# Two-layer cross-attention on one core: first bf16 parts on VectorE, the identity cast behind the first norm, seven steps of products of ones taken out

### Which function is being tuned?

```python
# layer 0
q = _ln(x, g_sa, b_sa)
q = q + _mha(q, q, q, sa_wq, sa_wk, sa_wv, sa_wo)          # 16 heads of 8
q = _ln(q, g_qca, b_qca)
k, v = _ln(ctx, g_kca, b_kca), _ln(ctx, g_vca, b_vca)
q = q + _mha(q, k, v, ca_wq, ca_wk, ca_wv, ca_wo)
h = _ln(q, g_out, b_out)
x = q + relu(h @ ffn_w1.T + ffn_b1) @ ffn_w2.T + ffn_b2
# layer 1, 2 heads of 64
x = x + _mha(x, x, sa_wq, sa_wk, sa_wv, sa_wo)
x = x + _swiglu(x, samlp_wg, samlp_wu, samlp_wd)
x = x + _mha(x, ctx, ca_wq, ca_wk, ca_wv, ca_wo)
x = x + _swiglu(x, camlp_wg, camlp_wu, camlp_wd)
```

### What does the change do?

Three things. The second and third bf16 part of the first sequence's projections are made by VectorE right after the rest, not by GpSimd. VectorE's cast of the identity to bf16 and the two small operations on it move from ahead of the first norm into the step that scales the context's weights. Seven of the 23 steps K are taken out, all seven from the first run of K in TensorE's order; every other letter keeps its place.

```diff
-WARM = 23
+WARM = 16
     "PE": (
-        "KKKKKKKKKKKKCKKCKKGGCKGKGCKDKKKKGGDGDAAG...
+        "KKKKKCKKCKKGGCKGKGCKDKKKKGGDGDAAG...
...
             def split(kind, b):        # GpSimd
+                if (kind, b) == ("ps", 0):
+                    return
                 n, c, out = SPLIT_NO[kind, b], CHAIN_OF[kind, b], part[kind]
...
             nc.vector.memset(q_stack["self"][:]...bitcast(fp32), 0.0).then_inc(stacks_set["self"], 1)
-            dve.wait_ge(const_loaded, 16)
-            nc.vector.tensor_copy(ident16[:, :], ident).then_inc(ident_set, 1)
-            nc.vector.tensor_reduce(neg_rows[:, :], ident.rearrange("p (e r) -> p e r", e=2)[:, :, NEG_ROWS],
-                                    mybir.AxisListType.XY, ALU.add, negate=True).then_inc(keep_set, 1)
-            dve.wait_ge(keep_set, 1)
-            nc.vector.tensor_scalar(keep[:, :], neg_rows[:, :], 1.0, None, ALU.add).then_inc(keep_set, 1)
...
             def ctx_weights(_):        # VectorE
+                dve.wait_ge(const_loaded, 16)
+                nc.vector.tensor_copy(ident16[:, :], ident).then_inc(ident_set, 1)
+                nc.vector.tensor_reduce(neg_rows[:, :], ident.rearrange("p (e r) -> p e r", e=2)[:, :, NEG_ROWS],
+                                        mybir.AxisListType.XY, ALU.add, negate=True).then_inc(keep_set, 1)
+                dve.wait_ge(keep_set, 1)
+                nc.vector.tensor_scalar(keep[:, :], neg_rows[:, :], 1.0, None, ALU.add).then_inc(keep_set, 1)
                 dve.wait_ge(w_second_loaded, 16)
...
                     nc.vector.tensor_tensor(rest[c][:, cols], ps[:, bank(kind, b), cols], part[kind][:, 0, :], ALU.subtract)\
                         .then_inc(less_made[c], 1)
+                if (kind, b) == ("ps", 0):
+                    dve.wait_ge(less_made[c], 1)
+                    nc.vector.tensor_copy(part[kind][:, 1, :], rest[c][:, :]).then_inc(part_made[c], 1)
+                    dve.wait_ge(part_made[c], 1)
+                    nc.vector.tensor_tensor(part[kind][:, 2, :], rest[c][:, :], part[kind][:, 1, :], ALU.subtract)\
+                        .then_inc(part_made[c], 1)
```

More of the change, by code:

```diff
@@ L219 @@
     "PE": (
[L220 to L227, removed]
+        "KKKKKCKKCKKGGCKGKGCKDKKKKGGDGDAAGAADAADAADAEAEAGAEEADEAAEWAEEWAAWEAEWEEGAWEEWGAEEDAAGWAGWADCAADCAAGC"
+        "EAECAEAEDAWEAEACWAEEAGAAGEEWAEEDWEAAWAEEAGAAEWAWAGWAGCAACCAACAEAEGAEAEGAEAEAWAEACEAGEAAEWAEEAGAWEAEA"
+        "WAEAEGAAEEAWAEAEGAWEAAWAEEAGAEAEAEAWAEEAWGEAAEWEAAEGAEAEWAAEEWGEEAAWAEAECAEAECAAECEAWEAAWACWAAEEWAAE"
+        "WCAWEAAECAWEEAACEAAEWAEAECLACEAAELCCAEEAWLAEAWCAEAELAECAWWEAAELLAEEAWAEEAALAEEAWACEAAEWAEEAWLAEEWAEE"
+        "ALEAAEWALEAAEWLCEAAEWACEAWAECEAAECWALWAEAELEAAECAWAEAEWLCAAWACEAAECWAEAELCAWEAAELAEEACAWCEEAAWLLAECA"
+        "ECLALEEAAWCAEAELAALEAEWAEAELAWEAAEWAALAEAEALEAAWAEEAWAELEEAAWALAAEELLEAAEWALWAEAELCEAAEWACAEAECAEAEW"
+        "EEAWCEAAEWAEAELLACEAEAWAEAECAWEEACEEAWWEELEELWEELEEWWLWLCYYCYLCYCLCYLCYLCYLZYZZYYZLYLYZLZYZLZYZYZLZL"
+        "ZYLZLZYZYLYYZLYZZYZZYZYZYZLZYYZZZ"
     ),
```

### What did one profiled run look like?

The page is one execution under the profiler, slowest core; times in us unless marked ns, Lnnn a source line. Parts: engine busy times, 40 slices in busy tenths (PEclk is TensorE's granted clock), DMA queues, the critical chain, the costliest instruction groups (busy, mean ns, idle before and its releaser), DMA issues.

```text
span 325.0 us, 6735 instructions
## 1 busy us (share of the span) xinstructions
PE 310.2 (95%) x2450; PEld 180.8 (56%) x2450; DVE 244.4 (75%) x499; ACT 225.2 (69%) x489; POOL 68.2 (21%) x227
## 2 busy tenths in 40 slices
PE   8789999989899999999999999999999998999996
PEld 5545455444544555545555455455555756756684
DVE  8469679769888888898897997999842648466534
ACT  3337767648678766887965796858878558569680
POOL 9224322622322222323221413222110000000000
PEclk9999999999999999999999999999999999999999
DMA  5285137441200000031000301000000000000000
GB/s 146 66 218 119 44 83 268 123 122 41 75 8 11 3 2 0 10 89 50 1 4 2 105 2 48 2 16 3 3 0 2 0 2 0 0 2 1 2 16 33
DMA packets 17025, 14.02 MB, mean 43 GB/s; under 512 B 1888, under 2 KB 16096, under 8 KB 16864
## 3 DMA queue, kind: packets, MB, share of 16 engines
q1 hardware_dynamic: 15984, 13.06, 14.6%
q10 hardware_dynamic: 1008, 0.52, 0.6%
HBM read 4.92 MB, written 0.52 MB: 17 GB/s over the span
## 4 chain that ended last, share of the span: by engine, by line
PE 78%; DVE 13%; ACT 3%; issue 2%; DMA 2%; ACTq 1%; POOL 0%; DVEq 0%
PE ps L1094 13%; PE ps L1052 8%; PE ps L1077 6%; PE ps L1264 5%; DVE neg_max L845 4%; PE ps L1272 4%; PE ps L1281 4%; PE ps L1250 4%; PE ps L1073 3%; PE ps L1214 3%; PE ps L979 3%; PE ps L1151 3%; PE ps L1111 3%; PE ps L1234 3%; PE ps L1121 2%
## 5 line engine op out<-in xcount | busy, mean ns | idle before, releaser
L845 DVE TENSOR_REDUCE neg_max<-ps 128x1 f32<-128x512 f32 (+1 forms) x192 | 125.6, 685 | 18.9 <-PE ps L1077 9.5
L675 ACT ACTIVATE probs_t<-ps 128x512 f32<-128x512 f32 x192 | 106.8, 598 | 32.0 <-PE ps L1052 30.4
L1077 PE MATMUL ps<-k_stack_cross,q_stack_cross 64*128 64x512 bf16 x128 | 40.8, 383 | 1.0 <-DVE neg_max L845 0.6
L583 POOL TENSOR_TENSOR neg_part<-neg_max,zeros 128x4 bf16<-128x4 f32 (+1 forms) x48 | 10.6, 221 | 144.8 <-DVE neg_max L845 144.8
L1052 PE MATMUL ps<-q_stack_cross,k_stack_cross 64*128 64x256 bf16 x256 | 38.7, 273 | 0.2 <-DVE q_stack_cross L828 0.2
L1094 PE MATMUL ps<-probs_t,v_ones_cross 128*32 128x256 f32 x512 | 34.0, 385 | 0.4 <-DVE heads L857 0.2
L893 DVE TENSOR_REDUCE b_neg<-ps 128x1 f32<-128x512 f32 (+1 forms) x24 | 15.4, 684 | 8.7 <-PE ps L1214 8.7
L1073 PE MATMUL ps<-k_stack_self,q_stack_self 64*128 64x256 bf16 x128 | 21.6, 273 | 0.3 <-DVE neg_max L845 0.2
L1052 PEld LDWEIGHTS ps<-q_stack_cross,k_stack_cross 64*128 64x128 bf16 x256 | 13.8, 94 | 14.3 <-issue 4.5
L1094 PEld LDWEIGHTS ps<-probs_t,v_ones_cross 128*32 128x32 f32 x512 | 13.9, 109 | 13.1 <-issue 6.1
L1077 PEld LDWEIGHTS ps<-k_stack_cross,q_stack_cross 64*128 64x128 bf16 x128 | 11.3, 93 | 17.2 <-DVE neg_max L845 9.4
(11 more groups left out here) (201 smaller groups left out, 593.7 us busy)
## 6 DMA issues: line engine op xcount, KB each, us to landing
k_stack_cross<-part_pc SPq DMA_DIRECT2D x24, 128.0 KB, 2.4
weights<-w_all SPq DMA_DIRECT2D x1, 1920.0 KB, 8.4
q_stack_self<-part_ps SPq DMA_DIRECT2D x24, 64.0 KB, 2.0
q_stack_cross<-part_qs SPq DMA_DIRECT2D x24, 64.0 KB, 2.0
k_stack_self<-part_ps SPq DMA_DIRECT2D x18, 64.0 KB, 2.0
c_in<-ctx_t SPq DMA_DIRECT2D x4, 256.0 KB, 3.6
weights<-w_all SPq DMA_DIRECT2D x1, 704.0 KB, 5.2
out_t<-b_out_cross SPq DMA_DIRECT2D x4, 128.0 KB, 1.8
```

Of the source, the lines that this page charges most:

```text
L675: nc.scalar.activation(probs_t[:, n // UNIT % 3, n % UNIT, :, :], ps[:, 2 + n % 2, :].rearrange("p (t q) -> p t q", t=2), ACT.Exp, scale=D ...
L845: nc.vector.tensor_reduce(out, src, AX, ALU.max, negate=True).then_inc(ring_done, 1)
L1077: last = mm(ps[:, i % 2, :], q_stack[u][half(h), b % 2, h // 2, p * P:(p + 1) * P], k_stack[u][half(h), b % 2, h // 2, :], start=True, sto ...
```

### What were the times without the change?

| | before |
|---|---|
| device time, median of 3 | 328.19 us (326.9, 328.19, 328.55) |
| profiled execution, its own time | 326.79 us |
| profiled execution, span | 325.0 us |
| TensorE busy | 310.2 us, 95% |
| VectorE busy | 244.4 us, 75% |
| ScalarE busy | 225.2 us, 69% |
| GpSimd busy | 68.2 us, 21% |
| granted TensorE clock, mean | 1.00 |

### What happened to the run time?

Run time stayed within half a per cent, down by 0.31%.

The changed kernel takes 326.67 us (median of 22, 326.13 to 328.03) against 327.71 us of before in the same executions (median of 22, 326.90 to 328.55): ratio 0.9969, 95% interval 0.9958 to 0.998. That is 1.04 us, or 0.3%.

The account below looks back on a forecast made before the run. A serial chain in the first 20 us was taken as the bound. Earlier norm and centring, not fully additive, gave 1.1 us, parts nothing, 0.1 us given back: 328.19 to 327.1 us, range 325.6 to 328.7.

Parts of the forecast that it names:

- the stretch: First 20 us, before the steady loop: bound by a serial chain whose shift reaches the end undiminished; 1.0 to 1.1 us.
- the leading products delay the first centring: TensorE's start: 24 products of ones kept it until 5.19 us; with 14 fewer, centring starts up to 1.3 us earlier.
- the first projection carries 1.1 us to the end: Behind the context's landing at 6.8 us: projection can start near 8.5 instead of 9.60, 1.1 us in all.
- the moved cast and the earlier norm: VectorE before the first norm: the cast, 3.25 us, delayed the norm's product; moved behind the norm, 0.7 us saved.
- The forecast's way to the slower side: TensorE idle before first centring: clock rises later, early products about twice as long, 329.9 us; slower by over 0.5%: 0.08.
- The parts on VectorE: First parts on VectorE, not GpSimd: some tenths earlier, but stacking waits on the sync queue until 14.10 us; counted nothing.

Follow-up runs that it names:

- the parts alone: Kernel before with only the second and third part of the first projections made by VectorE: 327.22 us against 327.87, ratio 0.9984.
- the parts put back: Changed kernel with the second and third part of the first projections made by GpSimd again: 327.62 us against 327.32 of before, ratio 1.0001.

### Why was the prediction right in its time and wrong in a step?

**The time.** 327.1 us was forecast against a median of 328.19 known then, 1.1 us less; measured were 1.04 us less than 327.71 (ratio 0.9969, interval 0.9958 to 0.998), 326.67 us, in the range and within 0.5%. That the number agrees is partly luck, since one step on the way to it did not hold, and since the repeated comparison gave 0.9985 (0.9967 to 1.0004).

**The main cause.** As far as the runs show it, the gain comes from the seven steps of products of ones taken out, that is 14 products ahead of the first centring. With 24 of them TensorE was busy with ones until 5.2 to 6.3 us, well past the landing of its first input near 3.6 us, and the context's centring started at 7.2 to 8.3 us; with ten they ended by 3.4 us, and where the clock rose early that centring started at 6.83. In five groups of executions with 24 leading products the fastest one took 326.50 to 326.90 us, in five groups with ten or none 326.13 to 326.44, whichever engine made the parts. That is about 0.4 us between the means of the two fives. That the medians of the first comparison differ by 1.04 us is in part chance, as is worked out below; no run isolates the whole of it.

**What held: the stretch, and that a shift in it reaches the end.** The claim was that the first 20 us are bound by a serial chain whose shift arrives undiminished. With seven steps of products of ones more ahead of the first centring (38 products for 24), the stacking of queries started at 16.36 us for 14.10 and the kernel took 1.0048 times as long, interval 1.0031 to 1.0065, some 1.6 us. Over nine traces the span behind the start of the stacking was 310.6 to 311.5 us, while that start went from 13.62 to 16.36.

**What held: the leading products delay the first centring.** The first input lands near 3.6 us; with 24 leading products the first centring started at 5.03 us in the trace of before, with 10 at 3.66 to 3.82 in four traces, with none at 3.89. Behind fewer than 24 it is the landing that sets it.

**The step that failed: that the first projection carries 1.1 us to the end.** The forecast had the first projection start near 8.5 instead of 9.60 us and took that as the gain. It started at 8.98, and the gain of 0.6 us was not worth anything: in the profiled pair the stacking started at 14.06 for 14.10. Two things are wrong in the step. One is the path. In the trace of before the chain did run through the cast, the norm and the first projection, but a second chain ran beside it, only 0.2 us shorter, and it bound the kernel after. (In that trace the leading products were not on the chain of waits at all, as VectorE reached the cast behind its own memsets.) The second chain goes through the context, its first half's centring, square, variance, logarithm and exponential, scaling, and the centring of its second half, 4 us in a row (7.33 to 11.35), to the stacking issues. Even in the execution in which the context's centring started at 6.83 us, as the forecast assumed, the first projection gained 0.92 us (8.68 for 9.60) and the stacking 0.48 (13.62 for 14.10). The other is the clock. The forecast left the early steps at their lengths of before; in the profiled pair they ran at the lower level, the centring 1.19 us for 0.60 and the variance 1.18 for 0.67, and the context's centring started at 7.33 us after and 7.21 before. So the moved cast and the earlier norm, which the forecast counted at 0.7 us, were mostly worth nothing: with the products put back and all else changed, the norm's product was 0.46 us earlier than before, the context's centring 0.2 us later, the stacking at 14.10 as before, and the ratio 0.999 (0.9974 to 1.0006). What the cast ahead of the norm does cost can be read from the distance from the context's centring to the square of its second half: 4.18 us in the trace of before, where the cast lasted 3.25 us and held the projection that stands ahead of the second half in TensorE's order; 3.97 us with the products put back and the cast moved. That is 0.2 us, and 0 where the cast lasts only 1.50 us (3.97 us in two such traces).

**The size that the trace of before hid: the clock's rise.** In that one trace 13 of the 24 leading products ran at the lower level, 213 ns apart, and ten at the upper one, 107 ns apart, with one between: 4.14 us. The level rises at another moment in another execution. A program that does the same steps as the kernel before up to 11 us, only its second and third parts are made by VectorE, had at least 23 of the 24 leading products at the lower level: 5.23 us, the first centring at 6.12 us, the context's at 8.30 for 7.21 although its input had landed by 6.8, and the stacking at 14.98 for 14.10. So the kernel before should have executions 0.9 us longer than the one that the forecast was read from. With 10 leading products that cannot happen in this way: they end by 3.4 us at the lower level. The two traces of the changed kernel have the stacking at 14.06 and 13.62 us. Set side by side, the stacking is 0.5 us earlier where the level rises early (13.62 for 14.10, rises near 5.1 and 3.9 us; up to 0.2 us of it is the cast) and 0.9 us earlier where it rises later (14.06 for 14.98, rises near 7.4 and 6.1 us). These pairs are chosen by their order only: the moment of the rise is not the same in them.

The times fit two groups of executions. The profiled ones with the stacking at 14.10 us took 326.79 and 326.50 us, the one at 14.98 took 327.74; those at 14.06 and 13.62 took 326.52 and 326.43. Of 22 executions of before, 11 lie at 326.9 to 327.6 us and 11 at 327.8 to 328.6; of 22 of the changed kernel, 18 lie at 326.1 to 327.1. So the median's gain of 1.04 us holds two things: the lower group lies about half a microsecond lower, and fewer executions fall in the upper one. The second part did not repeat everywhere: over all runs 43 of 105 executions with 24 leading products took more than 327.6 us and 20 of 70 with ten or none, but on the occasion on which three kernels with ten or none were timed it was 12 of 36, for 13 of 47 with 24. What sets this share stays open, since only the profiled executions show when the level rose. The changed kernel timed again gave 0.9985, interval 0.9967 to 1.0004, which holds both the first 0.9969 and no gain. With only the seven steps taken out the ratio was 0.9992 (0.9973 to 1.0011): the times of that kernel alone do not show the gain either.

The Trainium skill, TensorE: Matmul & The Clock Gate, Part 1, says that the number of products run at the lower level varies between runs of one kernel, since the monitor's phase at the kernel's start is not tied to it. The traces agree on the variation: 24 products in the same place took 4.14, 4.35 and 5.23 us in three kernels. That the phase is the reason no run here shows.

**What the change gives back.** With fewer products ahead of the first centring, the level rose later in most traces: between 5.1 and 10.0 us in five traces with ten or none, between 3.9 and 6.1 us in four with 24 or 38. In two of the five it was still the lower one during the context's centring (1.06 us for 0.60 us at 7.43 and 7.49 us), and the stacking started at 14.92 and 15.10 us, no earlier than before. The forecast's way to the slower side was this one: a clock that rises later because TensorE idles behind fewer products, with the kernel at 329.9 us, 1.7 us above before. It exists, but it gave 14.92 and 15.10 us for 14.10, 0.8 to 1.0 us, and those executions took 328.04 and 328.31 us. It did not decide the median.

**The parts on VectorE: nothing, as forecast.** The forecast counted zero, since the stacking waits for an earlier load on the sync queue. That load in turn waits for TensorE's centring of the next sequence (13.03 us before), which stands behind the context's variance in TensorE's order. The times alone would not have said so: the parts alone gave 0.9984 (0.9971 to 0.9996), the parts put back 1.0001 (0.9985 to 1.0017), the whole change 0.9969 and 0.9985. But the distance from the context's square to the stacking is 2.71 us in all nine traces, with the parts on either engine. So a kernel whose trace shows no effect of the change can read 0.9984 with 1 outside its interval. Differences of that size can come from the clock's rise, which shows in the traces, and from a later load, of the context at 84.6 us, which took 3.10 us before and 3.98 us without leading products, with the chain of waits running through it. How much of the times' differences each makes is not shown. In the chain of waits (start us, us, what) of before, then of the kernel without leading products:

```profile
84.63 3.10 DMA c_in<-ctx_t
```

```profile
84.64 3.98 DMA c_in<-ctx_t
```

### What carries over to other kernels?

Products that only keep TensorE busy must end before the first real input lands also when all of them run at the lower level: 24 of 256 columns take 4.14 to 5.23 us, 10 take 2.31. Taking them out has its price, as the level then rose later in most traces. When an early step is sped up, follow every chain that meets it further on, since here the first projection gained 0.6 us and the stacking of queries 0.04. And a difference of 0.3% between kernels whose start depends on the clock's rise needs the traces: compare distances between steps, one of which repeated to 0.01 us in nine traces, before reading a cause from medians of executions that spread by 0.5%.

### What was not expected of the hardware?

VectorE's cast of 128x128 to bf16 lasted 3.25 us in one execution, 1.50 us in three, and 0.22 us behind the norm, at 14.7 us, with GpSimd idle. In the first two cases it ended within 0.1 us of one of GpSimd's memsets: at 8.46 us behind the memset of 6.58 to 8.38 us, at 6.71 us behind the one of 3.13 to 6.65 us. Why it lasted to the end of the second memset in one execution and of the first in three others stays open. VectorE's own memsets of 128x2048, at the same time as GpSimd's, kept their 1.76 us in all traces. The Trainium skill, GPSIMD Engine Reference, 1. Specifications, says that GpSimd shares its SBUF interfaces with VectorE, with contention for VectorE instructions in a 2-port mode or with two SBUF inputs; the cast's lengths, 3.25 and 1.50 us beside GpSimd's memsets and 0.22 us without, would agree; whether it ran in such a mode no run here shows.

Without any leading product TensorE was at the upper level at 7.21 us, while with 10 of them it was still at the lower one at 7.49 us in another execution. So fewer leading products did not mean a later rise in each single execution, although with 24 or 38 of them it came by 6.1 us in all four traces.
